# A graph network on one core: three blocks of work made one, with a wait per producer, and a ring of 5 for 7

## The diff under test

The functions no longer open blocks. Each returns its program per engine as a `Stage`, and one block runs the three in order on each engine. The semaphores of the edge stage are kept, and not freed at its end. `parts`, `high`, the eight banks of PSUM and a shared buffer are allocated once. SyncE's loads of the node pass for its first three groups, and of the layers' weights, stand between the edge stage's setup and its stores; the store of the folded weights comes after the loop. The fallback runs each stage alone. Re-indented lines are left out here.

```diff
-RING = 7
+RING = 5
+Stage = namedtuple("Stage", "sp pool act pe dve")
...
+def run_together(nc, first, second, third):
+    with nc.Block() as block:
+        @block.sync
+        def _(sp):
+            setup, runs = first.sp
+            ahead, rest = second.sp
+            for part in (setup, ahead, runs, rest, *third.sp):
+                part(sp)
+        @block.gpsimd
+        def _(pool):
+            first.pool(pool)
+            second.pool(pool)
+            third.pool(pool)
...
 def edges(...):
         def sem(name):
-            return ctx.enter_context(nc.semaphore(name))
+            return kept_semaphore(nc, sems, name)
...
 def mlp(...):
-            load_h1(0)
-            load_h1(1)
+    def ahead_sp(sp):
+        if edge_sems:
+            sp.wait_ge(edge_sem("h1_out"), 16 * sum(n_dmas(g) for g in range(G)))
             sp.dma_start(lw[:, :, :], weight.rearrange("l p f -> p l f")).then_inc(lw_in, 16)
-            for g in range(G):
-                if g + 2 < G:
-                    load_h1(g + 2)
-                load_x(g)
-                if g == 1:
+        for g in range(3):
+            load_h1(sp, g)
+            load_x(sp, g)
+
+    def mlp_sp(sp):
                     sp.wait_ge(folded, pl.L)
                     sp.dma_start(fold_dram..., fold...).then_inc(fold_out, 16)
+        for g in range(3, G):
+            load_h1(sp, g)
+            load_x(sp, g)
             sp.wait_ge(fold_out, 16)
...
+    def mlp_pool(pool):
+        if edge_sems:
+            pool.wait_ge(edge_sem("zero_out"), 16)
+            pool.wait_ge(edge_sem("seam_step"), 5)
...
+    def mlp_pe(pe):
+        if edge_sems:
+            pe.wait_ge(edge_sem("seam_done"), 1)
+            pe.wait_ge(edge_sem("w_done"), 4)
+            pe.wait_ge(edge_sem("b2_step"), 1)
+            pe.wait_ge(edge_sem("b2_in"), 48)
...
-            for g in range(G - 3, G):
-                act.wait_ge(rows_out[g % 3], 2 * total(g, 3))
+    rows_stored = [(rows_out[g % 3], 2 * total(g, 3)) for g in range(G - 3, G)]
...
 def layers(...):
+        if edge_sems and isinstance(l, int) and l == 0:
+            pe.wait_ge(xT_ready, g + 1)
...
         def layers_pe(pe):
+        if edge_sems:
+            pe.wait_ge(u_ready, G)
             pe.sem_inc(wide_used, RING)
             m_groups_pe(pe, 0, range(early))
+        if edge_sems:
+            pe.wait_ge(vb_ready, G)
+            pe.wait_ge(x1_ready, G)
+            pe.wait_ge(xT_ready, G)
...
         def layers_other(engine, widen, sums, cell, messages, output):
+        if edge_sems:
+            engine.wait_ge(kept_semaphore(nc, edge_sems, "cnt_added"), 2 * pl.chunks)
...
         def output_sp(sp):
+        for s, n in rows_stored:
+            sp.wait_ge(s, n)
```

More of the change, by code:

```diff
@@ L1 @@
+from collections import namedtuple
 from contextlib import ExitStack
@@ new lines, in edges @@
+    chain, carry, seam_mask = [far[:, i * P:(i + 1) * P] for i in range(3)]
+    baseF = sb("baseF", [P, 2], F32)
+    base = sb("base", [1, R, 2], I32)
+    terms = sb("terms", [P, turns, 3, 4 * DEPTH], F32)
+    now = sb("now", [P, 3, 4 * DEPTH], F32)
+    iota_count = sb("iota_count", [P, TW], FP16)
+    iota_src = sb("iota_src", [P, P], BF16)
+    node = sb("node", [P, T], F32)
+    tile0 = sb("tile0", [P, T], F32)
+    walk0 = sb("walk0", [P, 1], F32)
+    shiftm = sb("shiftm", [P, 2 * P], F32)
@@ new lines, in edges @@
+    zero_row = sb("zero_row", [1, P], F32)
+    mv = sb("mv", [P, T, 2], F32)
+    stats = sb("stats", [P, 4, 6], F32)
+    rstd = sb("rstd", [P, T], F32)
+    has = rstd
+    shift = sb("shift", [P, T], F32)
+    xs_run = sb("xs_run", [P, max(T, DEPTH * 4), P], F32)
+    xs = xs_run
+    runs_b = xs_run[:, 0:DEPTH * 4, :].rearrange("p (b j) f -> p b j f", b=DEPTH)
+    rows = sb("rows", [P, DEPTH, 4, P], F32)
+    idx = sb("idx", [P, DEPTH, 4], I32)
+    w_now = sb("w_now", [P, 4 * DEPTH], F32)
@@ new lines, in edges @@
+    dumped_rows = terms.rearrange("p i s k -> p (i s k)")[:, 0:512]
+    ones_col = sb("ones_col", [P, 1], F32)
+    zero_col = sb("zero_col", [P, 1], F32)
+    odd_found = sb("odd_found", [P, 4], F32)
+    wraw = counts[:, 0, 0:1024].bitcast(F32)
+    graw = counts[:, 1, 0:3072].bitcast(F32)
+    countP, nodeP, termP, weightP = banks[0:2], banks[2], banks[3:5], banks[5:8]
+    x_in = [sem(f"x_in{i}") for i in range(GX)]
+    padded = sem("padded")
+    dstw_in = sem("dstw_in")
+    rows_in = sem("rows_in")
@@ new lines, in edges @@
+    srcw_in = sem("srcw_in")
+    ww_in = sem("ww_in")
+    w_in = sem("w_in")
+    small_in = sem("small_in")
+    zero_out = sem("zero_out")
+    consts = sem("consts")
+    ln_step = sem("ln_step")
+    rooted = sem("rooted")
+    var_ready = sem("var_ready")
+    scale_ready = sem("scale_ready")
+    normed = sem("normed")
+    h1_out = sem("h1_out")
+    edge_step = sem("edge_step")
+    based = sem("based")
+    terms_turned = sem("terms_turned")
+    terms_out = sem("terms_out")
+    w_turned = sem("w_turned")
@@ new lines, in edges @@
+    w_done = sem("w_done")
+    zeroed = sem("zeroed")
+    gathered = [sem(f"gathered{i}") for i in range(DEPTH)]
+    idx_ready = sem("idx_ready")
+    w_now_ready = sem("w_now_ready")
+    chunk_begun = sem("chunk_begun")
+    scaled = sem("scaled")
+    maxed = sem("maxed")
+    stored = [sem(f"stored{i}") for i in range(DEPTH)]
+    hot_ready = sem("hot_ready")
+    cnt_ready = sem("cnt_ready")
+    cnt_added = sem("cnt_added")
+    part_ready = sem("part_ready")
+    node_ready = sem("node_ready")
@@ new lines, in edges, with x_spans @@
+    last_turned = sem("last_turned")
+    carry_ready = sem("carry_ready")
+    carry_turned = sem("carry_turned")
+    seam_in = sem("seam_in")
+    seam_done = sem("seam_done")
+    seam_out = sem("seam_out")
+    pool_tiles, act_tiles, dve_tiles = slice(2, 6), range(6, 17), slice(17, T)
+    words = counts[:, :, :].bitcast(F32)
+    def x_spans(g):
+        a, b = 4 * g, min(4 * g + 4, T)
+        k = b - a - (1 if b == T and last < P else 0)
+        return ([(P, a, k)] if k else []) + ([(last, T - 1, 1)] if b == T and last < P else [])
@@ new lines, in runs_sp, with step @@
+    def runs_sp(sp):
+        by_walk = run_dram[0:pl.slots, :].rearrange("(p k) f -> p k f", p=P)
+        def step(c, u):
+            b = u % DEPTH
+            sp.wait_ge(maxed, 4 * c + 4)
+            to = by_walk[:, 4 * c:4 * c + 4, :] if isinstance(c, int) else by_walk[:, bass.ds(4 * c, 4), :]
+            sp.dma_start(to, runs_b[:, b, :, :]).then_inc(stored[b], 16)
+        for c in range(DEPTH):
+            step(c, c)
+        with sp.Fori(1, turns) as i:
+            for u in range(DEPTH):
+                step(DEPTH * i + u, u)
+        for b in range(DEPTH):
+            sp.wait_ge(stored[b], 16 * turns)
+        sp.wait_ge(zero_out, 16)
+        sp.wait_ge(small_in, 16 * 9)
+        sp.wait_ge(b2_in, 48)
@@ new lines, in mlp @@
+    agg_in = [ctx.enter_context(nc.semaphore(tag + f"agg_in{i}")) for i in range(3)]
+    lw_in = sem("lw_in")
+    lw_turned = sem("lw_turned")
+    lwT_ready = sem("lwT_ready")
+    fold_ready = sem("fold_ready")
+    folded = sem("folded")
+    fold_out = sem("fold_out")
+    u_rows = sem("u_rows")
+    h_turned = sem("h_turned")
+    aggfix = sem("aggfix")
+    u_ready = sem("u_ready")
+    v_ready = sem("v_ready")
+    vb_ready = sem("vb_ready")
+    leaky = sem("leaky")
+    o_ready = sem("o_ready")
@@ new lines, in mlp, with tiles, cols, move @@
+    x1_ready = sem("x1_ready")
+    ln = sem("ln")
+    root = sem("root")
+    h2_ready = sem("h2_ready")
+    rows_out = [sem(f"rows_out{i}") for i in range(3)]
+    h2_turned = sem("h2_turned")
+    xT_ready = sem("xT_ready")
+    def tiles(g):
+        return [(t, P if t < T - 1 else last) for t in range(4 * g, min(4 * g + 4, T))]
+    def cols(g):
+        a = 512 * g
+        return a, min(512, pl.N - a)
+    def move(eng, sb_tile, dram, g, to_dram, s):
+        ts = tiles(g)
+        fullt = [t for t, n in ts if n == P]
+        n_dma = 0
+        if fullt:
+            a = fullt[0]
+            k = len(fullt)
+            d = dram[P * a:P * (a + k), :].rearrange("(t p) f -> p t f", p=P)
+            s_ = sb_tile[:, 0:k, :]
+            (eng.dma_start(d, s_) if to_dram else eng.dma_start(s_, d)).then_inc(s, 16)
+            n_dma += 1
+        if len(fullt) < len(ts):
+            t, n = ts[-1]
+            d = dram[P * t:P * t + n, :]
+            s_ = sb_tile[0:n, t - 4 * g, :]
+            (eng.dma_start(d, s_) if to_dram else eng.dma_start(s_, d)).then_inc(s, 16)
+            n_dma += 1
+        return n_dma
@@ new lines, in n_dmas, with total, load_h1, load_x @@
+    def n_dmas(g):
+        ns = [n for _, n in tiles(g)]
+        return int(P in ns) + int(any(n < P for n in ns))
+    def total(g, ring):
+        return 16 * sum(n_dmas(k) for k in range(g % ring, g + 1, ring))
+    def load_h1(sp, g):
+        if g >= 3:
+            sp.wait_ge(u_rows, g - 2)
```

(319 more changed lines are left out.)

2073 lines of the change are left out of this document (810 added, 1263 removed).

## The computation

```python
h = relu(layernorm(x))
messages = h[src] * edge_weight[:, None]
agg = maximum of messages over the edges of each dst (0 where there are none)
u = (1 + eps) * h + agg
x1 = x + leaky_relu(u @ w1.T + b1) @ w2.T + b2
h2 = relu(layernorm(x1))
y = h2
for l in range(4):
    m = y @ weight[l]
    agg = segment_sum(m[src], dst)
    y = gru_cell(agg, y, w_ih, w_hh, b_ih, b_hh)
out = x1 + (y + h2)
```

## The kernel as it stood

| | before |
|---|---|
| time, median of 3 runs | 1091.78 us (1090.87 to 1093.18) |
| the profiled execution | 1091.7 us, its span 1089.9 us |
| TensorE (PE) busy in the span | 712.6 us, 65% |
| VectorE (DVE) busy | 665.4 us, 61% |
| ScalarE (ACT) busy | 657.4 us, 60% |
| GpSimd (POOL) busy | 441.3 us, 40% |
| TensorE busy from 672 to 772 us | 98.14 us of 100, granted clock 1.00 |
| TensorE busy from 560 to 570 us | 2.03 us of 10, granted clock 0.50 |

### Its profile

How to read it: one execution, slowest core, us unless ns; L and a number is a source line. 1 busy time by engine, 2 the same in 40 slices (tenths; PEclk the granted TensorE clock), 3 DMA queues, 4 the chain that set the end, 5 groups by cost and what they waited for, 6 DMA issues and landing times. The chain is left out here.

```text
span 1089.9 us, 13203 instructions
## 1 busy us (share of the span) xinstructions
PE 712.6 (65%) x2492; PEld 411.7 (38%) x2492; DVE 665.4 (61%) x1774; ACT 657.4 (60%) x1484; POOL 441.3 (40%) x462
## 2 busy tenths in 40 slices
PE   1344444444444444544523779999999999999993
PEld 1010000000100100100112467787778777877771
DVE  8877777777777777777742752346235633563324
ACT  5966666666666666666622676566556655665531
POOL 2777777777777777777726200000000000000002
PEclk9965555555565555555556879999999999999997
DMA  6333333333333333333316500000000000000015
GB/s 181 92 108 101 100 107 101 101 108 99 108 101 100 109 99 101 108 100 100 109 51 170 159 13 1 1 0 8 0 0 0 7 0 0 0 8 1 0 30 149
DMA packets 58275, 74.47 MB, mean 68 GB/s; under 512 B 11178, under 2 KB 36107, under 8 KB 58249
## 3 DMA queue, kind: packets, MB, share of 16 engines
q1 hardware_dynamic: 37628, 41.90, 11.8%
q0 software_dynamic: 14176, 29.06, 10.2%
q10 hardware_dynamic: 6444, 3.20, 1.1%
HBM read 39.61 MB, written 34.52 MB: 68 GB/s over the span
## 5 line engine op out<-in xcount | busy, mean ns | idle before, releaser
L381 POOL DMA_INDIRECT rows<-h_rows,idx x416 | 402.1, 967 | 144.1 <-issue 120.4
L532 PE MATMUL countP<-hot_cnt,hot_src 128*128 128x500 bf16 x416 | 206.5, 599 | 291.6 <-DVE hot_cnt L744 289.4
L1502 PE MATMUL aP<-wide,parts 128*128 128x448 f32 x1400 | 300.4, 373 | 1.0 <-ACT parts L1452 0.5
L1502 PEld LDWEIGHTS aP<-wide,parts 128*128 128x128 f32 x1400 | 263.8, 189 | 31.4 <-issue 7.4
L755 DVE SCALAR_TENSOR_TENSOR xs_run<-xs_run,now,rows 128x128 f32<-128x128 f32 x415 | 141.4, 341 | 115.0 <-ACT rows L477 114.5
L532 PEld LDWEIGHTS countP<-hot_cnt,hot_src 128*128 128x128 bf16 x416 | 27.2, 109 | 479.7 <-DVE hot_cnt L744 223.7
L1738 POOL TENSOR_TENSOR counts<-counts 128x512 f32<-128x512 f32 x5 | 6.7, 1365 | 465.0 <-DMA counts<-x_rows 465.0
L1476 ACT CAST wide<-counts 128x1344 fp32r<-128x1344 uint8 x140 | 173.2, 1309 | 2.7 <-PEq L1657 2.7
L744 DVE TENSOR_SCALAR hot_cnt<-iota_count,now 128x500 bf16<-128x500 f16 x416 | 145.3, 370 | 0.0
L765 DVE TENSOR_TENSOR counts<-countP,counts 128x500 f32 x208 | 140.2, 674 | 7.1 <-PE countP L532 0.2
L477 ACT ACTIVATE rows<-rows,w_now 128x128 f32<-128x128 f32 x416 | 132.4, 389 | 6.7 <-DMA rows<-h_rows,idx 6.7
(11 more groups left out here) (192 smaller groups left out, 651.6 us busy)
## 6 DMA issues: line engine op xcount, KB each, us to landing
run_rows<-xs_run SPq DMA_DIRECT2D x104, 256.0 KB, 2.0
rows<-h_rows,idx POOLq DMA_INDIRECT x416, 2.5
xs_run<-in_x_dram SPq DMA_DIRECT2D x6, 256.0 KB, 4.6
h_rows<-xs_run SPq DMA_DIRECT2D x6, 256.0 KB
h<-h_rows SPq DMA_DIRECT2D x6, 256.0 KB, 4.1
xr<-in_x_dram SPq DMA_DIRECT2D x6, 256.0 KB, 3.1
x_rows<-xr ACTq DMA_DIRECT2D x6, 256.0 KB, 3.0
h_rows<-h ACTq DMA_DIRECT2D x6, 256.0 KB, 2.9
```

The source lines that it names most:

```text
L381: pool.indirect_dma_start(out=rows[:, b, j, :], out_offset=None, in_=h1_dram, in_offset=bass.IndirectOffsetOnAxis(ap=idx[:, b, j:j + 1], a ...
L532: mm = nc.tensor.matmul(countP[v][:, 0:TW], hot_src[:, u % 2, 2 * v + j, :], hot_cnt[:, 2 * v + j, :], start=(j == 0), stop=(j == 1))
L1502: mm = nc.tensor.matmul(aP[c % 2][:, 0:W], parts[:, t, k, :], wide[:, slot_of(c, j), t % FIVE, :], start=(t == 0 and k == 0), stop=(t == T ...
```

## Forecast, written ahead of the run

Three stages follow one another and the change acts on the two seams between them, with the node pass paced by its gathers. Sum: 1091.8 - 9 - 1 - 2.5 + 0.5 + 0.5 gives 1080 us, range 1074 to 1087.

## Measured

Change in run time: -1.0%.

The changed kernel takes 1080.68 us (median of 4 runs, 1079.58 to 1081.12) against 1091.49 us of the kernel before beside it (also 4 runs): a ratio of 0.9895, 95% interval 0.9879 to 0.9911. The profiled execution has a span of 1079.4 us, 10.56 us less than before.

What follows compares the result with a forecast made beforehand.

Steps and rivals of the forecast that it cites:

- The first seam: Edge loop's last scatter to node pass's first gather: with a wait per producer GpSimd goes on at about 567, minus 9 us.
- The node pass: Paced by its gathers, it keeps its length; first loads and weight products leave its start, easing traffic: minus 1 us.
- The second seam: Last copy into xT to TensorE's first group: TensorE needs only ready groups, wide copies the counts alone; minus 2.5 us.
- Freed semaphores at the end: Three semaphores still freed at a scope's end now cost at the end of the program: plus 0.5 us.
- The loads ahead of the loop: Loads placed ahead of the edge loop may hold its first gathers: plus 0.5 us.
- The ring: Ring of 5: a chunk's last five widening casts wait for TensorE, moving into idle time at layer ends; 0 to plus 2 us.
- The strongest way to a slower kernel: Shorter ring holds TensorE about 0.6 us at each of 27 chunk changes: plus 16 us, near 1096 us; slower: 0.04.

## Afterwards

### Why the prediction was right, and where only its total was

The change made the kernel faster by 10.8 us (1091.49 to 1080.68 us), and the main cause is one instruction: the drain that GpSimd ran where the edge stage's block ended, 8726 ns, during which the other engines had finished and stood still. The changed kernel with that drain put back on GpSimd alone took 1088.98 us, and from the edge stage's last scatter to the node pass's first gather it took 11.84 us again, against 12.11 us before and 2.52 us in the changed kernel.

The forecast was 1080 us, in a range of 1074 to 1087. Step by step:

- *The first seam, minus 9 us.* Right in size (9.59 us between last scatter and first gather; the scatter landed 2.3 us after its issue, where the forecast had about 3). The forecast read VectorE's idle time of 11.77 us as the end of a scope and not work, and didn't say what takes the time there. The trace of the kernel before has no clearing of the edge stage's semaphores in that stretch; it has GpSimd's drain. The gap and the release by GpSimd's sequencer were on view; the instructions on the releaser's source line name the drain.
- *The node pass, minus 1 us.* Wrong, and the step that failed most: the pass was to keep its length, paced by its gathers, and lose 1 us by having less traffic beside them; it became 4.48 us longer. There was less traffic (132 in place of 187 GB/s while the gathers were issued), but the issue took 31.3 to 31.7 us in the four traces with the early loads and 31.4 to 32.4 us in the four without, so at most a part of the 1 us is there. The growth lies behind the last gather, where the gathers don't set the pace. What was missed is the order in SyncE's queue: the change pairs each load of `h1` (the first stage's rows) with the load of `x` of the same group, and the load of `x` waits for stores, so the next `h1` waits too. VectorE then waited three times for `h1`, 5.8 us. With the order of before put back, and the early loads kept, the pass took 53.3 us in place of 56.8 and the kernel 1075.99 us. So the early loads gained the pass nothing that is seen against its 52.28 us before, and the order of the loads behind them cost it 3.5 us, part of which may be a lower granted clock (0.64 in place of 0.77 behind the last gather).
- *The second seam, minus 2.5 us.* Right in kind, 3.30 us measured. The single block is the lesser part of it: with a meeting of all engines put back there, the seam grew by 1.2 us and the kernel took 1081.16 us, within the uncertainty. The other 2 us go with a wait for the pass's last stores that left ScalarE for SyncE: with the meeting but without that wait TensorE began 0.58 us after the last copy into `xT`, and 2.65 us before. That move was not tried alone.
- *Freed semaphores at the end, plus 0.5 us.* Nothing: from the last copy of the aggregate to the end it is 32.06 us in both traces, before and after.
- *The loads ahead of the loop, plus 0.5 us.* Nothing that can be told apart: first gather of the loop to its last scatter takes 540.4 us before and 540.6 after. The first gather itself began at 23.42 and 24.20 us, and between 22.7 and 24.6 us in the other runs, with and without the change.
- *The ring, 0 to plus 2 us.* Right, at its low end: the kernel before with the ring of 5 alone took 1091.56 against 1091.69 us. As forecast the casts that widen the counts wait for TensorE: in the changed kernel ScalarE's sit idle 46.2 us in place of 2.7. TensorE's products wait 1.0 us in both.
- *The layers, not in the sum.* They gained 3.10 us. Eleven of the 28 chunks of products took 0.21 us longer before, 2.3 us together. In the kernel before, the ring of 5 alone, the message buffers moved alone and the gates' buffers moved alone left chunks of both durations. Its cause is open.

So it is luck that the total came out within 1 us, because misses cancelled: the node pass 5.5 us worse than forecast, the layers 3.1 and the two seams 1.4 us better. The strongest way to a slower kernel that was named, TensorE held by the shorter ring at each change of chunk, didn't occur.

### What to carry to other kernels

Where every engine stands idle at a stage's end, ask the trace for the sequencer's instructions on the releaser's line: a drain after indirect transfers can cost more there than the meeting of the engines (8.7 us here, against some 0.3 and 1.2 us for the meetings at the two seams). When loads are moved ahead, write down the order of the issuing queue after the move, and look for a load behind one that waits for stores. And compare the two traces stage by stage even when the total agrees with the forecast.

### What the runs showed of the hardware

- GpSimd's drain after the edge stage's indirect transfers took 8726 ns, to the nanosecond, in all five traces that have it (the kernel before, three variants of it, and the changed kernel with the drain put back), and began after the last of them had landed (566.3 and 566.2 us in the first and the last). What it does in that time isn't seen. At the end of the node pass before, a drain of 8152 ns on GpSimd began at 604.4 us, while three gathers were still to be issued (the last to 608.9 us), and was hidden behind other engines' work; it ended 3.6 us after that gather.
- The edge loop isn't paced by TensorE's clock: the granted clock from 24 us to the loop's end was 0.56 in the changed kernel and 0.88 in the one with the old order of loads, and from first gather to last scatter they took 540.6 and 540.4 us.
- Fifty products of the same shapes took 10.64 or 10.85 us in neighbouring chunks at a granted clock of 1.00, also where the ring has 5 slots, so that every chunk reads the same addresses. Their results go to two PSUM banks in turn, and there the third chunk of the first layer (from 665.67 us) and the fourth of the second (from 788.52 us) both take the longer time, and they write to different banks; so neither bank is the cause by itself.
